# Adding the products of paired states by an accumulating DMA instead of on TensorE

### Which function is being tuned?

```python
def step(h, inp):
    d_t, B_t, C_t, x_t = inp
    dA = jnp.exp(d_t[..., None] * A)
    h = dA * h + (d_t * x_t)[..., None] * B_t[:, None, :]
    y = jnp.einsum('ben,bn->be', h, C_t)          # sum over the 16 states
    return (h, y)
...
y = ys.transpose(1, 0, 2) + D_skip * xi
y = y * jax.nn.silu(z)
return y @ out_proj_w
```

### Which lines change?

For the states n = 1, 3, ..., 13 GpSimd, after its own product of state n, issues a DMA that reads the product of state n-1 (512 KB in SBUF) and adds it to the product of state n in place. TensorE then adds only the odd state's buffer, at unit 2n+5, and counts it as two. States 14 and 15 are still added one by one, at units 0 and 1 of the next chunk. The number of buffers stays four.

```diff
+PAIRS = (NS // 4, NS // 4 - 1)
...
+        paired = [sem(f"paired{b}") for b in range(2)]
...
                     pool.tensor_tensor(out=hc[:, total % NC_BUF, half, :], in0=h[:, total % NHB, half, :],
                                        in1=c_rows[:, m % 2, n % 2 * T:(n % 2 + 1) * T],
                                        op=ALU.mult).then_inc(hc_ready, 1)
+                if n % 2 == 1 and n < NS - 1:
+                    pool.wait_ge(hc_ready, s.count("B", NS * NH, (n + 1) * NH))
+                    pool.dma_start(out=hc[:, total % NC_BUF, :, :], in_=hc[:, (total - 1) % NC_BUF, :, :],
+                                   accum_op=ALU.add).then_inc(paired[n // 2 % 2], 16)
...
             def add_state(s, k, half):
 
-                if k % 2 == 0:
-                    return
-                if s.has("B") and k > 1:
-                    stage, n = "B", k // 2 - 1
-                elif s.has("C") and k == WHEN["C_last"] + 1:
-                    stage, n = "C", NS - 1
+                if s.has("B") and k % 4 == 3 and k > 3:
+                    stage, n = "B", k // 2 - 2
+                    pe.wait_ge(paired[n // 2 % 2], 16 * (PAIRS[n // 2 % 2] * s.chunk("B") + n // 4 + 1))
+                elif s.has("C") and k in (0, WHEN["C_last"] + 1):
+                    stage, n = "C", NS - 2 + (k > 0)
+                    pe.wait_ge(hc_ready, s.count(stage, NS * NH, n * NH + half + 1))
                 else:
                     return
-                pe.wait_ge(hc_ready, s.count(stage, NS * NH, n * NH + half + 1))
                 add = pe.matmul(state_bank[half][:, :], ident[:, :], hc[:, s.count(stage, NS, n) % NC_BUF, half, :],
                                 start=False, stop=(n == NS - 1))
                 if half == NH - 1:
-                    add.then_inc(added, 1)
+                    add.then_inc(added, 1 if stage == "C" else 2)
```

### What did one profiled run look like?

The page is one execution under the profiler, slowest core; times in us unless marked ns, Lnnn a source line. Parts: engine busy times, 40 slices in busy tenths (PEclk is TensorE's granted clock), DMA queues, the critical chain, the costliest instruction groups (busy, mean ns, idle before and its releaser), DMA issues. The chain is left out here.

```text
span 1165.5 us, 14857 instructions
## 1 busy us (share of the span) xinstructions
PE 933.5 (80%) x4488; PEld 581.5 (50%) x4488; DVE 828.9 (71%) x1257; ACT 526.8 (45%) x1159; POOL 598.4 (51%) x593
## 2 busy tenths in 40 slices
PE   3458567888988898898979897989889979778715
PEld 1123233565556555664655555656555557566601
DVE  2198888888798778977887878877897994333210
ACT  1534634634563645454555555465636333423301
POOL 1166557546674468537664657455854772331051
PEclk9679888999998999899989899999999999898956
DMA  4110113446444545443454435445444554465400
GB/s 120 37 64 37 55 45 134 144 163 224 147 149 147 172 146 184 146 168 124 157 177 156 158 134 192 152 139 176 161 163 163 185 186 127 144 210 167 131 27 10
DMA packets 81537, 160.73 MB, mean 138 GB/s; under 512 B 12337, under 2 KB 55442, under 8 KB 81458
## 3 DMA queue, kind: packets, MB, share of 16 engines
q1 hardware_dynamic: 77362, 151.38, 39.5%
q0 software_dynamic: 4096, 8.40, 2.3%
HBM read 143.35 MB, written 16.38 MB: 137 GB/s over the span
## 5 line engine op out<-in xcount | busy, mean ns | idle before, releaser
L563 POOL TENSOR_TENSOR hc<-h,c_rows 128x512 f32<-128x512 f32 x256 | 326.3, 1286 | 215.5 <-DVE h L1015 174.9
L1015 DVE TENSOR_TENSOR_SCAN h<-decay,carry,bank 128x512 f32<-128x512 f32 x256 | 327.6, 1280 | 26.0 <-issue 0.9
L842 PE MATMUL bank<-hc,ident 128*128 128x512 f32 x512 | 275.1, 640 | 0.0
L1007 DVE TENSOR_TENSOR bank<-dx,bank 128x512 f32<-128x512 f32 x256 | 176.9, 691 | 18.5 <-PE bank L779 10.1
L798 PEld LDWEIGHTS bank<-xsT,w_tile 128*128 128x128 f32 x960 | 128.8, 205 | 93.7 <-issue 84.1
L1024 DVE SCALAR_TENSOR_TENSOR th_gate<-th_gate,bank 128x512 f32<-128x512 f32 x120 | 81.4, 678 | 131.4 <-ACT th_gate L625 131.0
L798 PE MATMUL bank<-xsT,w_tile 128*128 128x128 f32 x960 | 143.2, 296 | 34.5 <-DVE th_gate L1024 21.0
L593 ACT ACTIVATE decay<-delta,a_neg 128x512 f32<-128x512 f32 x256 | 169.4, 713 | 0.1
L809 PE MATMUL bank<-xsT,w_tile 128*128 128x128 f32 x960 | 134.2, 286 | 0.0
L602 ACT ACTIVATE xsT<-bank,w_rms 128x128 f32<-128x128 f32 x120 | 44.0, 367 | 196.5 <-PE bank L789 196.5
L820 PE MATMUL bank<-w_tile,hid 128*128 128x128 f32 x960 | 129.7, 279 | 1.7 <-DVE hid L1035 1.7
(11 more groups left out here) (156 smaller groups left out, 1009.4 us busy)
## 6 DMA issues: line engine op xcount, KB each, us to landing
w_tile<-in_L_attn_experts SPq DMA_DIRECT2D x120, 768.0 KB, 4.4
c_rows<-c_dram SPq DMA_DIRECT2D x64, 512.0 KB
xs<-xs_dram SPq DMA_DIRECT2D x120, 64.0 KB, 3.9
ys_dram<-ys SPq DMA_DIRECT2D x120, 64.0 KB, 4.2
x_in<-in_L_attn_hidden_states SPq DMA_DIRECT2D x8, 256.0 KB, 3.0
out<-y_out SPq DMA_DIRECT2D x8, 256.0 KB, 2.4
xs_dram<-h SPq DMA_DIRECT2D x2, 960.0 KB, 6.4
xs_dram<-hn,slot POOLq DMA_INDIRECT x64
```

Of the source, the lines that this page charges most:

```text
L563: pool.tensor_tensor(out=hc[:, total % NC_BUF, half, :], in0=h[:, total % NHB, half, :], in1=c_rows[:, m % 2, n % 2 * T:(n % 2 + 1) * T], ...
L842: add = pe.matmul(state_bank[half][:, :], ident[:, :], hc[:, s.count(stage, NS, n) % NC_BUF, half, :], start=False, stop=(n == NS - 1))
L1007: dve.tensor_tensor(out=u_bank[:, :], in0=dx[q][:, half, :], in1=b_bank[:, :], op=ALU.mult).then_inc(u_ready, 1)
L1015: dve.tensor_tensor_scan(out=h[:, s.count("B", NS, n) % NHB, half, :], data0=decay[:, n % ND, half, :], data1=u_bank[:, :], initial=carry[ ...
```

### What were the times without the change?

| | |
|---|---|
| time, median of three | 1164.81 us |
| the profiled execution | 1167.21 us, its span 1165.5 us |
| TensorE busy | 933.5 us (80%) |
| VectorE busy | 828.9 us (71%) |
| ScalarE busy | 526.8 us (45%) |
| GpSimd busy | 598.4 us (51%) |
| mean granted TensorE clock | 0.911 |
| hardware DMA queue | 151.38 MB, 39.5% of 16 engines |
| software DMA queue | 8.40 MB, 2.3% of 16 engines |

### What was predicted before the run?

TensorE was taken to set the pace mid-run, with VectorE next at 95 us a chunk; chunks of 108 instead of 116 us save 8 us over six full chunks, about 48 us, giving 1117 us, range 1090 to 1152.

### Did it help?

The kernel now needs 1.2% more time.

The changed kernel takes 1180.98 us (median of four; 1177.69 to 1181.28) against 1165.75 us before, beside it on the same chips: a ratio of 1.012, 95% interval 1.0103 to 1.0137. It is 15 us slower; 1117 us was forecast.

What follows compares the result with a forecast made beforehand.

Steps and rivals of the forecast that it cites:

- TensorE sets the pace, and VectorE would be next: 8 us a chunk.: Mid-run chunks: TensorE busy about 105 of 116 us falls to about 90, VectorE at 95 becomes busier; chunk takes 108.
- the gain of 48 us: Over six full chunks: 8 us saved in each, about 48 us in all.
- the sum: Whole kernel: 8 us a chunk over six full chunks, about 48 us gained, giving 1117 us.
- 120 were forecast: TensorE's additions: seven states in sixteen lose theirs, 7/16 of 275.1 us, 120 us in the kernel, 15 a chunk.
- 1.10 times 95: Chunk length after: stretches last 1.10 times their busiest engine; VectorE at 95 gives about 106 us, taken as 108.
- The first two chunks gain nothing much.: From 118 to 234 us TensorE is busy for only 84.45 us against VectorE's 98.00, so little gain there.
- An issue costs GpSimd 986 ns, and it stays under 76 of 108 us.: GpSimd: 56 added issues at 986 ns, 7 us more a chunk, busy under 76 of 108 us.
- The transfer lands in about 5 us and is hidden.: Accumulating DMA: 512 KB read twice, written once, about 5 us; the pair would be added 17.6 us after the product.
- a transfer of 20 us: Strongest slow side: TensorE waits about 4 us at 56 pairs, 220 against 48 gained, near 1335 us; slower 0.13.

### Why was the prediction wrong?

**What made the kernel slower.** GpSimd now issues 56 DMAs of some 0.94 us, its busy time grows from 598 to 653 us, and its tensor products come later. They then run while VectorE has an instruction with two inputs in SBUF, and that instruction waits for a whole run of them: in the combine, where VectorE adds up the experts' outputs, one addition took 4.75 us and ended within 0.2 us of GpSimd's four products. The median addition takes 0.35, and the longest in the same chunk took 1.35 before. VectorE is busy for 845.5 us instead of 828.9 with the same 1257 instructions, 16.6 us more, and the kernel is 15 us slower; the combine alone grew from 24.8 to 37.9 us. The stretches of the scan in which this happens, those of states 13 and 14 in the fourth to last chunk, are 11.3 us longer together. The direct test: with TensorE's work left as it was and no DMA added, but GpSimd kept busy for about 3.2 us per chunk at two places by filling a buffer that nothing reads, the kernel took 1180.8 us, as slow as the change. With each transfer cut from 512 KB to 512 bytes it took 1179.8 us, so it isn't the bytes; with the transfers beside TensorE's full work, at a mean granted clock of 0.913 as before, it took 1183.6 us, so the loss needs no lower mean clock. Close behind the holds the clock adds to it: in that test with the fills, state 15 of the fourth chunk, in which TensorE is busy throughout, took 6.63 us at 0.74 instead of 5.87 at 0.83. How much this makes in the changed kernel was not measured.

The page "SBUF — State Buffer" of the Trainium skill, section "Who interferes with whom", says that a VectorE instruction with two SBUF inputs contends with a GpSimd instruction that reads SBUF, and that one with at most one such input, outside the 2-port performance modes, doesn't. The traces agree: `delta`, an instruction of VectorE with two such inputs, took 3.36 and 3.95 us beside GpSimd's products and 1.23 without, and the 256 products of VectorE that read PSUM kept their 0.69 us. A cast of one SBUF input took up to 1.37 us instead of 0.42, and up to 1.38 before the change; whether it ran in such a mode no run here shows.

**"TensorE sets the pace, and VectorE would be next: 8 us a chunk."** This is the step that failed. With the removed TensorE work alone, and no transfer, the kernel took 1165.05 us, 0.9995 of the kernel before: the gain of 48 us measured as nothing, and the issues, put at nothing in the sum, cost the 16 us from there to 1181. A busy share of 90% over a chunk was read as the limit of every state in it. State by state it isn't: a state with VectorE busy for 5.12 of 5.45 us keeps that length, and in the fourth to seventh chunk states 9, 10 and 14 keep their 23.7 us though TensorE's busy time in them falls from 21.0 to 15.7. Elsewhere part came back by TensorE's clock, which fell from 0.911 to 0.877 in the mean: its busy time fell by 62 us where 120 were forecast. In the first two chunks state 8 even lost 2.7 us in the mean, at a clock of 0.86 and 0.83 instead of 1.00. The two parts were not measured one without the other. The sum has two slips that change little: 1.10 times 95 is 104 to 105, not 106, and a middle chunk takes some 124 us, not the 116 of the stretch.

**"The first two chunks gain nothing much."** Right in the total, 184.2 us before and 185.8 after, but partly by luck: in them states 2 and 13 became 5.6 us shorter and state 8 became 4.7 us longer.

**"An issue costs GpSimd 986 ns, and it stays under 76 of 108 us."** The price was nearly right (0.94 us), and GpSimd was busy for 75 us in a stretch of 116, as added up. What was wrong is that an engine with that much idle time can be late free of charge. Its order is fixed, and ahead of the combine it has 8 gathers to issue, and then a queue of products.

**"The transfer lands in about 5 us and is hidden."** Right: 5.5 us in the median, and TensorE waited 8.0 us for the transfers in the whole kernel. The way to the slow side that was named, a transfer of 20 us, is not what happened.

**What stays open.** With states 10 to 13 added one by one on TensorE and five pairs by DMA, states 13 and 14 were nearly as short as before, and yet the kernel took 1183.1 us: 7 us more in the first three chunks, almost all of it in state 8, and 8 us more behind the last scan, where the change does nothing directly. That last part took 200.6 us before, 205.1 with the removed work alone and no issue added, and between 198.5 and 208.6 in the other kernels; why was not tested. So not all of the changed kernel's 15 us is shown to be holds. Nor do the prices add: with nothing taken from TensorE, the first five transfers alone cost 10 us, the last two 17 and all seven 18.

### What carries over to other kernels?

Before work is handed to an engine that seems idle, look at what its next instructions run beside: GpSimd's products over SBUF hold up VectorE's instructions with two inputs in SBUF, and such a hold is booked as VectorE's busy time, not as a wait; an instruction whose longest run is far above its median shows it (4.75 us against 0.35 for the combine, 3.40 against 1.23 for `delta`, in the changed kernel). A busy share of 90% over a stretch does not say what the work there is worth: compare the lengths of its states, or leave the work out once and time that. And a relieved TensorE may be granted a lower clock, so count what is removed at the clock after.

### What was not expected of the hardware?

- A VectorE instruction with two inputs in SBUF waits not only for the GpSimd instruction under way but for a whole run of them: 4.75 us past four products, in the changed kernel and with transfers of 512 bytes alike. GpSimd's products are stretched as well, 2.87 us for two instead of 2.50.
- An accumulating DMA of 512 KB from SBUF to SBUF lands in 5.5 us (4.5 to 9.8), beside 40 to 50% of other DMA load, and costs GpSimd as much to issue as one of 512 bytes (0.94 us in the median for both).
- TensorE's mean granted clock was 0.911 with all its work and 0.877 with the additions of seven states in sixteen removed. With all its work and VectorE held, the mean stayed at 0.914 while the clock in state 15 of the fourth chunk, behind such holds, was 0.74 instead of 0.83.
